# Activation transposed by VectorE and ScalarE copies except in the final visit, slot rows loaded as blocks, first visit and first batch's chain rebuilt

## What was changed

Expert part. VectorE turns GA in 32x32 blocks (GB); 16 copies of 32 partitions by 160 elements put the blocks on their partitions, 6 of them by VectorE and 10 by ScalarE, into one of two buffers GAT. Only the final visit still uses TensorE transposes, with two copies, one by each engine. The slot rows of visits 2 to 19 are read from `slots` in blocks, by 8 DMAs of 32 partitions with runs of 128 bytes, and turned on VectorE; their 4 routing numbers come by a ninth DMA. TensorE's order is now gate and up of t, down of t-1.

First batch. The two reciprocals of VectorE become Ln and Exp on ScalarE, as in the other batches. The numerator's sum of the first half moves from GpSimd to VectorE, the recurrence comes ahead of the second division's use, the first forward scan starts ahead of the product ek*v, and small operations are moved. Dummy products ahead of `project` and `to_rows` go from 7 to 4 each, those ahead of the visits from 6 to 9.

```diff
+        def load_slots(t):
+            i, j = t % NXK, ORDER[t]
+            for r in range(NQ):
+                for cc in range(CC):
+                    c0 = cc * P + r * QUAD
+                    sp.dma_start(XK[r * QUAD:(r + 1) * QUAD, i, cc, :, :],
+                                 blocks[j, :, :, c0:c0 + QUAD]).then_inc(s_xk[i], 16)
+            sp.dma_start(XM[:, i, :], tiles[:, j, C:ROW]).then_inc(s_xm[i], 16)
...
-        def act_t(t):
-            act.wait_ge(s_at_done, t + 1)
-            a.copy(GAT, psA).then_inc(s_att_done, 1)
+        def shift(t, p):
+            act.wait_ge(s_gb_done, t + 1)
+            if t >= 2:
+                act.wait_ge(s_dn_done, t - 1)
+            for q, r in BY_ACT:
+                dst, src = shifted(p, q, r)
+                last = a.copy(dst, src)
+            last.then_inc(s_att_done, 1)
...
+        def slot_x(t, p):
+            i = t % NXK
+            dve.wait_ge(s_xk[i], 16 * CC * NQ * ((t - 2) // NXK + 1))
+            dve.wait_ge(s_up_done, t - 1)
+            v.transpose(XST[:, p, :, :].rearrange("p c n -> p (c n)"),
+                        XK[:, i, :, :, :].rearrange("p c q j -> p (c q j)")).then_inc(s_xkt_done, 1)
...
             v.tensor_tensor(GA, SG, psGU[p][:, I:2 * I], ALU.mult).then_inc(s_ga_done, 1)
+            v.transpose(GB, GA).then_inc(s_gb_done, 1)
+            for q, r in BY_DVE:
+                dst, src = shifted(p, q, r)
+                last = v.tensor_copy(dst, src)
+            last.then_inc(s_atd_done, 1)
...
-            if t + 1 < NTILES:
-                slot_x(t + 1, (t + 1) % 2)
-            act_t(t - 1)
             gate_up(t, t % 2)
             down(t - 1, (t - 1) % 2)
-        act_t(NTILES - 1)
-        down(NTILES - 1, (NTILES - 1) % 2)
+        turn_last()
+        down(LAST, LAST % 2)
...
         def first_front():
-            keys(0, 1)
-            scans(0, 1, 0, False)
+            scans(0, 1, 0, False, parameters)
             scans(0, 1, 0, True)
             euk_v(0, 1, 0)
-            sums(0, 1, 0, both=False)
-            divided(0, Z1)
-            sigmoid_times(0, Z1)
-            dve.wait_ge(s_ns0, 1)
+            sums(0, 1, 0, den_first=True)
+            gated_first()
             scans(0, 1, 1, False)
             scans(0, 1, 1, True)
             euk_v(0, 1, 1)
             sums(0, 1, 1, both=False)
-            divided(1, X2T)
-            recurrence(0, 1)
-            sigmoid_times(1, X2T)
+            attention(0, 1)
+            gated(0, 1, 1, X2T)
```

More of the change, by code:

```diff
@@ L51 @@
 NYB = 4
-NXS = 4
+QUAD = 32
+NQ = P // QUAD
+NXK = 3
+LAST = NTILES - 1
+NLA = 3
 SEG = T + 1
@@ L177, in build @@
     s_rows_done = sem("rows_done")
-    s_xs = [sem("slot_rows_%d" % i) for i in range(NXS)]
+    s_xs = [sem("slot_rows_%d" % i) for i in range(2)]
+    s_xk = [sem("slot_blocks_%d" % i) for i in range(NXK)]
+    s_xm = [sem("slot_meta_%d" % i) for i in range(NXK)]
+    s_xkt_done = sem("slot_blocks_turned")
     s_xt_done = sem("xt_done")
@@ L184, in build @@
     s_ga_done = sem("ga_done")
-    s_at_done = sem("at_done")
+    s_gb_done = sem("act_blocks")
+    s_atd_done = sem("act_shifted_dve")
     s_att_done = sem("att_done")
@@ L204, in build @@
     s_wb_b = sem("second_weights_b")
-    s_tk_done = sem("slot_tokens")
+    s_ti_done = sem("slot_tokens")
+    s_psa_done = sem("last_act_turned")
+    s_lastc_done = sem("last_act_copied")
     def sb(name, shape, dt=F32):
@@ L229, in build @@
     PAR = sb("params", [P, 84])
-    XS = sb("slot_rows", [P, NXS, ROW])
+    XS = sb("slot_rows", [P, 2, ROW])
+    XK = sb("slot_blocks", [P, NXK, CC, NQ, QUAD])
+    XM = sb("slot_meta", [P, NXK, ROW - C])
     XST = sb("slot_x_t", [P, 2, CC, P])
@@ L280, in build @@
                     ("sc", 2), ("lt", 2), ("ls", 2), ("ls2", 2), ("lp", 2), ("la", 2), ("lq", 2), ("lm", 2),
-                    ("ct", 4), ("ctt", 4), ("df", 4), ("os", 4), ("op", 4), ("dec", 16), ("eps", 1), ("one", 1)):
+                    ("ct", 4), ("ctt", 4), ("df", 4), ("os", 4), ("dec", 16), ("eps", 1), ("one", 1)):
         col[name] = (at, n)
@@ L324, in build @@
     GA = carve(dead, used2, I)
-    GAT = carve(dead, used2, I)
+    GAT = [carve(dead, used2, I) for _ in range(2)]
+    GB = WIN[:, :, :, :].rearrange("p g c n -> p (g c n)")[:, 0:I]
     YB = sb("weighted", [P, NYB, C])
@@ L341, in build, with shifted @@
     psGU = [flat[:, 0:3 * 512], flat[:, 3 * 512:6 * 512]]
-    psA = flat[:, 6 * 512:6 * 512 + I]
-    psX = flat[:, 6 * 512 + I:6 * 512 + I + C]
+    psA = [flat[:, 6 * 512:6 * 512 + NLA * P], flat[:, 7 * 512:7 * 512 + I - NLA * P]]
     LOGC = TB * E
     CUMC, TOTC = 64, 64 + TT * E
+    def shifted(p, q, r):
+        src = GB[q * QUAD:(q + 1) * QUAD, :].rearrange("p (i r j) -> p i r j", r=NQ, j=QUAD)[:, :, r, :]
+        dst = GAT[p][r * QUAD:(r + 1) * QUAD, :].rearrange("p (i q j) -> p i q j", q=NQ, j=QUAD)[:, :, q, :]
+        return dst, src
+    BY_DVE = [(q, q) for q in range(NQ)] + [(0, 1), (1, 0)]
+    BY_ACT = [(q, r) for q in range(NQ) for r in range(NQ) if (q, r) not in BY_DVE]
     block = ctx.enter_context(nc.Block())
@@ L383, in _ @@
         tiles = slots.rearrange("(j p) c -> p j c", p=P)
-        for t in range(NXS):
-            sp.dma_start(XS[:, t, :], tiles[:, ORDER[t], :]).then_inc(s_xs[t], 16)
[L386 to L391, removed]
+        blocks = slots.rearrange("(j q i) c -> j i q c", q=NQ, i=QUAD)
+        def load_slots(t):
[6 more added lines that the diff above has]
+            sp.dma_start(XM[:, i, :], tiles[:, j, C:ROW]).then_inc(s_xm[i], 16)
+        for t in range(2):
+            sp.dma_start(XS[:, t, :], tiles[:, ORDER[t], :]).then_inc(s_xs[t], 16)
+        for t in range(2, 2 + NXK):
+            load_slots(t)
+            if t == 2:
+                sp.wait_ge(s_base, B)
+                sp.dma_start(out_v[:, B - 1, :, :], BASE[:, :, :]).then_inc(s_out_stored, 16)
+        for t in range(2 + NXK, NTILES):
+            sp.wait_ge(s_xkt_done, t - NXK - 1)
+            sp.wait_ge(s_w_done, t - NXK + 1)
+            sp.wait_ge(s_ti_done, t - NXK + 1)
+            load_slots(t)
     @block.gpsimd
@@ L443, in _ @@
         g.tensor_tensor(par("sc"), par("lp"), par("lm"), ALU.add).then_inc(s_sc_ok, 1)
[L446 to L455, removed]
+        pool.wait_ge(s_den1, 1)
+        pool.wait_ge(s_fb1, 1)
+        pool.wait_ge(s_euv1, 1)
+        g.tensor_tensor(two(EU[1][:, 1, :]), data(SF[:, 1, :]), two(EU[1][:, 1, :]), ALU.add).then_inc(s_ns1, 1)
         pool.wait_ge(s_sl_done, 1)
@@ L482, in _ @@
         pool.wait_ge(s_down_done, B)
-        for i in range(NXS):
-            pool.wait_ge(s_xs[i], 16)
+        pool.wait_ge(s_xk[2], 16 * CC * NQ)
         for m in range(2):
@@ L621, in _ @@
         tanh_x(0, 1)
+        invert(0, 1, 0)
         act.wait_ge(s_sc_ok, 1)
@@ L624, in _ @@
         beta(0, 1)
+        invert(0, 1, 1)
         tanh_x1(0, 1)
@@ L658, in _, with silu @@
             tanh_gate(B - 1, c)
[L661 to L667, removed]
+        def silu(t, p):
             act.wait_ge(s_gate_done, t + 1)
-            if not first:
+            if t:
                 act.wait_ge(s_ga_done, t)
             a.activation(SG, psGU[p][:, 0:I], ACT.Silu).then_inc(s_sg_done, 1)
-        def act_t(t):
-            act.wait_ge(s_at_done, t + 1)
-            a.copy(GAT, psA).then_inc(s_att_done, 1)
+        def shift(t, p):
[6 more added lines that the diff above has]
+            last.then_inc(s_att_done, 1)
         for t, ps in ((0, psI), (1, psR)):
@@ L680, in _ @@
         base_rows(B - 1, B)
-        silu(0, 0, True)
+        silu(0, 0)
         for t in range(1, NTILES):
-            act_t(t - 1)
-            if t + 1 < NTILES:
-                slot_x(t + 1, (t + 1) % 2)
-            silu(t, t % 2, False)
-        act_t(NTILES - 1)
+            shift(t - 1, (t - 1) % 2)
+            silu(t, t % 2)
+        act.wait_ge(s_psa_done, 1)
+        a.copy(GAT[LAST % 2][:, 0:NLA * P], psA[0]).then_inc(s_att_done, 1)
     @block.vector
@@ L733, in euk_v, with scans @@
                                    ALU.mult).then_inc((s_euv0, s_euv1)[L], 1)
-        def scans(n, n1, L, back):
+        def scans(n, n1, L, back, after_first=None):
             if not back:
                 dve.wait_ge((s_d0, s_d1)[L], n1)
-                dve.wait_ge(s_ekv, n1)
+                dve.wait_ge(s_ek, n1)
             for k in range(2):
+                if after_first and k == 1:
+                    keys(n, n1)
+                    after_first()
+                if k == 1 and not back:
+                    dve.wait_ge(s_ekv, n1)
                 if back:
@@ L759, in sums @@
                                    ALU.add).then_inc((s_sum0, s_sum1)[L], 1)
-            if both:
+            if both and not den_first:
                 v.tensor_tensor(two(EU[L][:, 1, :]), data(SF[:, 1, :]), two(EU[L][:, 1, :]),
@@ L764, in sums @@
             v.tensor_scalar(EU[L][:, 0, :], EU[L][:, 0, :], 1e-8, None, ALU.max).then_inc((s_den0, s_den1)[L], 1)
```

(118 more changed lines are left out.)

37 lines of the change are left out of this document (10 added, 27 removed).

## What the kernel has to compute

```python
# per batch and channel, over the tokens; decay from w and cond
ek = exp(min(k, 30));  nf, df = scan(ek * v), scan(ek);  nb, db = the same in reverse
num = nf + nb - ek * v + euk * v;   den = df + db - ek + euk
z = sigmoid(r) * (num / max(den, 1e-8)) * (0.8 + 0.2 * tf)
# gated linear recurrence on z, then x = x + it; then the first layer again on x
alpha = exp(-8 * softplus(lam) * sigmoid(z @ Wg.T + bg)); beta = sqrt(1 - alpha**2 + 1e-6)
h_t = alpha * h_(t-1) + beta * sigmoid(z @ Wi.T + bi) * z
# experts: top 2 of 8, weights comb; I = 640, H = 256
act = silu(x @ wg[e].T) * (x @ wu[e].T)
out = sum_e comb[:, e] * (act @ wd[e].T) + two shared experts
```

## Baseline

| | before |
|---|---|
| median of 3 runs | 343.41 us (343.39 to 343.41) |
| profiled execution, its own time | 346.84 us |
| its span | 344.9 us |
| PE busy | 296.9 us (86%) |
| DVE busy | 186.5 us (54%) |
| ACT busy | 122.0 us (35%) |
| POOL busy | 75.7 us (22%) |
| granted clock of TensorE, mean | 0.965 |
| chain that ended last, PE share | 49% |
| chain that ended last, DVE share | 24% |

### Profiler output for the unedited kernel

How to read it: one execution, slowest core, us unless ns; L and a number is a source line. 1 busy time by engine, 2 the same in 40 slices (tenths; PEclk the granted TensorE clock), 3 DMA queues, 4 the chain that set the end, 5 groups by cost and what they waited for, 6 DMA issues and landing times.

```text
span 344.9 us, 4230 instructions
## 1 busy us (share of the span) xinstructions
PE 296.9 (86%) x1336; PEld 219.1 (64%) x1336; DVE 186.5 (54%) x448; ACT 122.0 (35%) x224; POOL 75.7 (22%) x91
## 2 busy tenths in 40 slices
PE   0281978999797989799997999999999999999980
PEld 0161857879686968688884575555755556776660
DVE  5989889889998989848450222222223222222220
ACT  5135653857386637512202212212212212212110
POOL 5825000000000000002772012304233332212211
PEclk9995898999999999969999999999999999999997
DMA  8999940000000000699336931374633332311121
GB/s 247 434 353 362 428 192 0 0 2 30 0 0 0 30 1 0 216 387 356 112 109 150 398 80 31 57 249 73 234 46 48 47 49 44 47 15 17 15 30 15
DMA packets 14993, 42.30 MB, mean 123 GB/s; under 512 B 1664, under 2 KB 12160, under 8 KB 13184
## 3 DMA queue, kind: packets, MB, share of 16 engines
q1 hardware_dynamic: 10032, 28.80, 22.9%
q0 software_dynamic: 4800, 13.14, 15.9%
q10 hardware_dynamic: 144, 0.14, 0.3%
HBM read 32.96 MB, written 9.12 MB: 122 GB/s over the span
## 4 chain that ended last, share of the span: by engine, by line
PE 49%; DVE 24%; issue 9%; POOL 8%; ACT 6%; DMA 2%; DVEq 0%; ACTq 0%; SPq 0%; POOLq 0%
PE ps L1225 30%; PE ps L1226 8%; POOL slots L464 4%; DVE sb_weights L741 4%; DVE sb_weights L744 4%; PE ps L1251 3%; PE ps L1133 2%; DVE sb_weights L753 2%; PE ps L1144 1%; DVE sb_gate_times_tanh L817 1%; PE ps L1095 1%; PE ps L1219 1%; DVE sb_weights L774 1%; DVE sb_weights L758 1%; ACT L549 1%
## 5 line engine op out<-in xcount | busy, mean ns | idle before, releaser
L1133 PE MATMUL ps<-sb_x_t,sb_weights 128*128 128x256 f32 x320 | 72.3, 383 | 7.1 <-DVE sb_shared_act L823 7.1
L1225 PE MATMUL ps<-sb_weights,sb_slot_x_t 128*128 x192 | 71.6, 522 | 0.8 <-ACT sb_slot_x_t L679 0.7
L1133 PEld LDWEIGHTS ps<-sb_x_t,sb_weights 128*128 128x128 f32 x320 | 60.7, 192 | 16.7 <-DVE sb_shared_act L823 8.7
L1056 DVE TENSOR_TENSOR sb_shared_act<-sb_shared_act,ps 128x640 f32<-128x640 f32 x20 | 16.4, 821 | 86.4 <-PE ps L1225 69.3
L478 POOL DMA_INDIRECT out<-sb_weighted,sb_slot_token_idx x24 | 37.4, 1557 | 104.2 <-DVE sb_slot_token_idx L1072 56.2
L1225 PEld LDWEIGHTS ps<-sb_weights,sb_slot_x_t 128*128 128x128 f32 x192 | 35.3, 190 | 32.6 <-issue 31.8
L464 POOL DMA_INDIRECT slots<-sb_x_rows,sb_slot_idx x16 | 15.8, 985 | 133.2 <-DVE sb_slot_idx L994 128.6
L1144 PE MATMUL ps<-sb_weights,sb_shared_act 128*128 128x256 f32 x160 | 39.2, 400 | 4.2 <-DVE sb_shared_act L823 4.2
L1225 PE MATMUL ps<-sb_weights,sb_shared_act 128*128 x160 | 37.7, 382 | 0.9 <-ACT sb_shared_act L675 0.9
L1144 PEld LDWEIGHTS ps<-sb_weights,sb_shared_act 128*128 128x128 f32 x160 | 31.3, 199 | 10.8 <-DVE sb_shared_act L823 6.6
L675 ACT COPY sb_shared_act<-ps 128x640 f32<-128x640 f32 x20 | 13.8, 692 | 62.0 <-PE ps L1251 62.0
(11 more groups left out here) (188 smaller groups left out, 372.4 us busy)
## 6 DMA issues: line engine op xcount, KB each, us to landing
sb_weights<-wall SPq DMA_DIRECT2D x10, 1920.0 KB, 14.2
slots<-sb_zero_row SPq DMA_DIRECT2D x1, 2600.0 KB, 24.5
sb_slot_rows<-slots SPq DMA_DIRECT2D x20, 130.0 KB, 2.2
out<-sb_base_rows SPq DMA_DIRECT2D x4, 256.0 KB, 2.1
sb_weights<-fT SPq DMA_DIRECT2D x1, 768.0 KB, 5.5
sb_weights<-xT SPq DMA_DIRECT2D x1, 768.0 KB, 7.0
out<-sb_weighted,sb_slot_token_idx POOLq DMA_INDIRECT x24, 3.8
sb_weights<-fT SPq DMA_DIRECT2D x1, 256.0 KB, 3.6
```

The source lines that it names most:

```text
L1056: v.tensor_tensor(GA, SG, psGU[p][:, I:2 * I], ALU.mult).then_inc(s_ga_done, 1)
L1133: last = mm(PS[:, c % 4, g * T:(g + 1) * T], WE[:, E + j, a0:a0 + P], X2T[:, hc, :], start=(hc == 0), stop=(hc == CC - 1))
L1225: return mm(out_cols, lhsT, wflat[:, bass.ds(e * WCOLS + a0, n)], start=start, stop=stop)
```

## Expected

TensorE was taken to set the pace of the visits through its products alone. Sum: 343.4 - 13.7 (transposes) - 1.0 (GA wait) + 1.5 (stalls) - 2.6 (first batch) = 327.6 us, range 323 to 335 us.

## On the chip

The kernel now needs 4.2% less time.

| | before | after |
|---|---|---|
| median time | 343.7 us (343.39 to 346.70, 6 runs) | 330.12 us (328.27 to 331.94, 6 runs) |
| ratio after / before | | 0.9581, 95% interval 0.9528 to 0.9633 |
| profiled execution, its own time | 346.84 us | 330.24 us |
| its span | 344.9 us | 328.4 us |
| PE busy | 296.9 us | 278.2 us |

The changed kernel is faster by 13.6 us (343.7 - 330.12). The time of one kernel scatters by some us from execution to execution, and the trace of before is one of its long ones (346.84 us), so the two traces differ by 16.5 us of span and not by 13.6.

What follows compares the result with a forecast made beforehand.

Steps and rivals of the forecast that it cites:

- Transposes leave the path: In about 18 visits, TensorE no longer does the transposes, 0.76 us of each 7.22 us period: 13.7 us less.
- TensorE's wait for GA in the first visit goes: In the first visit, TensorE no longer waits for GA: about 1 us less.
- The new work fits beside the products: In each visit, Silu, GA, block transpose and copies loop in about 5.7 us, within the products' 6.46 us.
- Stalls: At the start and in mixed visits, stalls take back 1.5 us of the gain.
- First batch: Ln and Exp beside the recurrence replace a 3.35 us reciprocal; second half ends about 2.6 us earlier, first gains little.
- Rival: the adding DMAs: In the visits, block loads stretch each addition from 4.54 to 5.9 us; additions end at about 348 us; slower kernel: 0.05.

Runs made afterwards that it cites:

- the repeated run: The changed kernel once more, unaltered, on one chip with the kernel before and the held-back-gathers edit: 332.15 us, ratio to before 0.9609.

## Afterwards

### Why the prediction was right in direction and near in size

The prediction was 327.6 us (323 to 335); 330.1 us was measured. The main cause of the outcome: TensorE sets the pace of the 20 visits, and the transposes, 0.76 us in a plain visit, left it. The 17 visits from the first mixed one to the end took 128.33 us before and 115.35 us after. With 7 idle transposes per visit put back on TensorE, and all else as changed, they took 127.91 us, and the kernel 345.4 us instead of 330.1 (other executions of the changed kernel: 332.2).

- **Transposes leave the path: -13.7 us predicted for 18 visits, 0.76 us each.** Right. The period of a plain visit went from 7.22 to 6.46 us, which is what its 22 products take. The last 17 visits became 13.0 us shorter; putting the transposes' time back returned 12.6 of them, and 0.4 us is a shorter wait in the last visit (0.45 us instead of 0.88), as two engines copy there instead of one.
- **TensorE's wait for GA in the first visit goes, -1.0 us predicted.** It did not go. TensorE waited 0.77 us for GA there before, and 1.02 us for ScalarE's ten copies after. What made up for it is that the transposes left the first three visits too, about 3 x 0.76 us: with the stall described below taken away, these visits took 2.3 us less than before.
- **The new work fits beside the products: a loop of Silu, GA, block transpose and copies of about 5.7 us in 6.46.** Right. The loop took 5.97 us: ten copies of ScalarE were estimated at 3.0 us and took 3.32 us, the block transpose of 128 x 640 elements 0.85 us. ScalarE still waited 0.48 us for TensorE before each Silu. The Trainium skill, page "Vector Engine (DVE) Microarchitecture Reference", section "3.8 The reshape front-end and per-opcode configuration", states one element per cycle per lane for this transpose. The trace agrees as far as it goes: 0.85 us for 640 and 0.45 us for 256 elements per partition are 1.04 ns per element, and VectorE's product GA over the same 640 elements took 0.82 us, so turning costs no more per element than a product.
- **Stalls, +1.5 us at the start and in mixed visits: this step was too small.** The first three visits came out 3.2 us longer than before (24.2 against 21.0 us), while without the stall they are 2.3 us shorter (18.7 us). The loads of the slot blocks for the fourth visit, in runs of 128 bytes, shared the DMA engines with two gathers of 2 MB and landed up to 12.3 us after their issue (2.2 us is the median). The kernel before issued these gathers only when the rows of the first four visits had landed; the changed kernel waits for the blocks of the third visit alone. VectorE works in order and stood 4.5 us for them with the scaling of visit 0 behind; TensorE needed that scaling's bank and stood 3.5 us; then it ran for some us at a lower granted clock (0.66 over 5 us), and ten products took 3.58 us instead of 2.32. Issuing the gathers after the blocks of the fourth visit, and nothing else, brought the kernel from 332.2 to 327.4 us on one chip, and the first three visits from 24.0 to 18.7 us; 1.5 us of that came back in the visits behind, where the next blocks met the gathers. The prediction had looked for such a contention at the adding DMAs in every visit, not at the gathers at the start. The Trainium skill, page "DMA: Bandwidth & Descriptors", section "Queues, rings and completion order", says that each DMA engine takes turns between the rings that have work, a packet at a time. The traces agree with it as far as they go: from 176 to 200 us the loads' queue moved 0.94 MB in 4493 packets and the gathers' queue 3.93 MB in 288, so the loads' packets were the small ones, and they landed late while the large ones were in flight. No run here shows the turns themselves.
- **First batch, reciprocals of 3.35 us turned into Ln and Exp beside the recurrence: -2.6 us predicted, all in the second half; the first half "gains little".** The size was near by luck. In the changed kernel's first trace VectorE was free for the second batch 2.9 us earlier (34.63 against 37.53 us), but only 1.4 us came from the second half and 1.5 us from the first. In the second half the reciprocal's 3.35 us gave way to three more products on VectorE and a wait of 0.48 us for ScalarE. With the old chain alone put back, VectorE was free 2.7 us later than in that trace. But in the second trace of the changed kernel it was free only 0.9 us earlier than before (36.60 us), since TensorE's first projection took 5.68 us instead of 3.72, ScalarE had its input that much later, and VectorE stood 1.83 us for ScalarE. Three of the six traces with the new first batch are like that; what decides it stays open, and that the change cut the dummy products ahead of this projection from 7 to 4 is a candidate that no run tests.
- **Rival: the adding DMAs, stretched to 5.9 us each.** It did not come about. Before, the fifth started at 232.5 us, not at about 230, and the smallest distance was 4.48 us. Their median from issue to landing was 3.8 us before and after. In the stretch in which one waited for the other they mostly started 4.5 to 4.9 us apart (4.5 to 4.6 before), until 300 us of the span, and no scaling into YB held TensorE up there.

With 5.3 us (24.0 - 18.7) in place of 1.5 the sum is 331.4 us, near the measured 330.1. What stays open is the size of the scatter. The time of the kernel before ranged from 343.4 to 348.8 us. Its trace, and that of the kernel with the old first batch and the new visits, have a stretch at the router where TensorE was granted 0.50 of its clock; the six traces of kernels with the new first batch have none there. It costs some 3 us where it occurs. Whether the new first batch removes it or whether the eight traces fell so by chance, the runs don't tell; the kernel with the new first batch and the old visits was shorter in each of its 4 executions (341.0 to 342.8 us) than any of the 13 of before beside it.

### What to carry to other kernels

Where one engine is busy end to end, take the period of one round and subtract the work that must stay on it: the rest is what moving work away can give, as long as the loop through the other engines stays shorter than the new period. Then read the first rounds by themselves, since a prefetch that is fast in the steady state may meet a one-time bulk transfer on the DMA engines. An engine that works in order passes such a late load on to whoever waits for the next thing in its list, and the wait may be paid a second time in a lower clock: in all four traces with a wait of 2.7 to 3.5 us in the third visit the granted clock fell to between 0.66 and 0.79 behind it, but behind another wait of 2.7 us, in the fourth visit, it stayed at 1.00. When a change replaces one ordering of transfers by another, look at what the old waits kept apart.

### What the runs showed of the hardware

- Ten ScalarE copies of 32 x 160 f32 from SBUF to SBUF, on other partitions than they came from, took 3.32 us back to back, 0.33 us each; six of VectorE 1.56 us, 0.26 us each. ScalarE's copy of 128 x 640, with 4 times the partitions and 4 times the elements in each, took 0.69 us before.
- 8 loads of 16 KB each, in runs of 128 bytes, landed in 2.2 us (median) and took 0.43 us each to issue. Beside a gather of 2 x 2 MB the issue of eight took 7.61 us instead of 3.76, and a landing up to 12.3 us.
- A GpSimd sum of 128 x 512 beside VectorE was not free: the VectorE operation ahead of the recurrence's scan took 1.46 us from 27.83 us on, while GpSimd worked (27.27 to 28.74 us). The same operation took 0.69 us in the fourth batch, and 0.69 us in the first batch of the repeated run, where it started after GpSimd had ended.
- TensorE can run slower where the granted clock reads 1.00: 16 products of the first projection took 3.72 us in five traces and 5.5 to 5.7 us in three, all with 1.00 in the windows around them.
